# A four-stage network on one core: one load of the points, an input in two loads, and first-head gating inside the state-space loop

**Trace summary.** How to read it: one execution, slowest core, us unless ns; L and a number is a source line. 1 busy time by engine, 2 the same in 40 slices (tenths; PEclk the granted TensorE clock), 3 DMA queues, 4 the chain that set the end, 5 groups by cost and what they waited for, 6 DMA issues and landing times. The chain is left out here.

```text
span 856.1 us, 18140 instructions
## 1 busy us (share of the span) xinstructions
PE 723.5 (85%) x6550; PEld 406.9 (48%) x6550; DVE 562.4 (66%) x1284; ACT 479.9 (56%) x635; POOL 285.0 (33%) x247
## 2 busy tenths in 40 slices
PE   6896888998789876899992977876599999999992
PEld 4565665576445554344441544545334444444441
DVE  3865679986676456677754675536766767676753
ACT  1564555524455633678771444453477878787871
POOL 0300046702010002455531213340344545666740
PEclk9999999999999995999996998899699999999996
DMA  6000530003343034111114348824322375412114
GB/s 200 1 1 1 212 158 1 1 1 96 100 137 94 6 126 148 32 45 44 45 33 131 101 118 255 233 80 154 127 68 89 127 257 192 143 64 69 64 51 160
DMA packets 55055, 84.80 MB, mean 99 GB/s; under 512 B 10516, under 2 KB 46612, under 8 KB 51764
## 3 DMA queue, kind: packets, MB, share of 16 engines
q1 hardware_dynamic: 47464, 66.91, 24.4%
q0 software_dynamic: 7072, 16.66, 6.0%
q10 hardware_dynamic: 432, 0.07, 0.0%
HBM read 58.58 MB, written 12.32 MB: 83 GB/s over the span
## 5 line engine op out<-in xcount | busy, mean ns | idle before, releaser
L2384 PE MATMUL psum<-ring,f_x_t 128*32 x432 | 197.3, 600 | 1.2 <-DVE f_x_t L2181 1.2
L2388 PE MATMUL psum<-f_w_up,f_x_t 128*32 128x512 f32 x864 | 197.7, 600 | 0.0
L2187 DVE COPY f_w_up<-ring 128x2048 f32 x108 | 131.6, 1220 | 10.1 <-issue 9.5
L2284 ACT ACTIVATE f_w_down<-ring 128x1024 f32 x108 | 108.4, 1057 | 0.0
L2409 PE MATMUL psum<-ring,f_gated_t 128*32 x432 | 102.1, 379 | 1.7 <-issue 1.7
L2413 PE MATMUL psum<-f_w_down,f_gated_t 128*32 128x256 f32 x1296 | 102.8, 379 | 0.0
L2388 PE MATMUL psum<-h,f_x_t 128*32 128x512 f32 x216 | 99.5, 604 | 0.0
L2388 PE MATMUL psum<-x,f_x_t 128*32 128x512 f32 x216 | 97.9, 596 | 0.0
L2384 PEld LDWEIGHTS psum<-ring,f_x_t 128*32 128x32 f32 x432 | 43.4, 110 | 109.6 <-issue 109.6
L2078 POOL DMA_INDIRECT rows_out<-f_y,f_to_row x36 | 64.6, 1794 | 88.8 <-DVE f_y L2203 50.7
L2069 POOL DMA_INDIRECT f_xs<-rows_in,f_from_row x54 | 73.4, 1359 | 35.8 <-PE psum L2372 15.9
(11 more groups left out here) (300 smaller groups left out, 1549.8 us busy)
## 6 DMA issues: line engine op xcount, KB each, us to landing
ring<-in_f_experts SPq DMA_DIRECT2D x24, 1536.0 KB, 7.7
a_stack_q<-a_parts SPq DMA_DIRECT2D x96, 64.0 KB, 2.0
a_stack_k<-a_parts SPq DMA_DIRECT2D x96, 64.0 KB, 2.0
rows_in<-h SPq DMA_DIRECT2D x4, 1024.0 KB, 10.8
ring<-rows_out SPq DMA_DIRECT2D x8, 512.0 KB, 5.6
earlier_y<-f_y POOLq DMA_DIRECT2D x18, 128.0 KB, 3.3
f_earlier_y<-earlier_y POOLq DMA_DIRECT2D x18, 128.0 KB, 3.2
ring<-in_a_wqkv SPq DMA_DIRECT2D x2, 768.0 KB, 4.2
```

The lines of the kernel that those rows point to most:

```text
L2187: dve.tensor_copy(w_up[tile, q % 2], k.ring[:, bass.ds(at[tile - 1], 2 * CT * CHUNK)]).then_inc(s_uv, 1)
L2284: act.activation(w_down[:, tile - 1, q % 2, :], k.ring[:, bass.ds(at[tile - 2] + 2 * CT * CHUNK, CHUNK // P * C)], ACT.Copy).then_inc(s_da, 1)
L2384: pe.matmul(psum[0:QUARTER, 2 * b + side, :], x_t[:, b, t, 0:QUARTER], k.ring[:, bass.ds(at + start, CHUNK)], start=first, stop=final, til ...
L2388: last = pe.matmul(psum[rows, 2 * b + side, :], x_t[:, b, t, rows], w_up[tile, b][:, start:start + CHUNK], start=first, stop=final, tile_p ...
```

**Starting point.**

- median of 3 runs: 861.62 us (860.15 to 863.77)
- profiled execution, its own time: 857.79 us
- its span in the profile: 856.1 us
- mean granted TensorE clock: 0.941 of full speed
- busy PE / DVE / ACT / POOL: 723.5 / 562.4 / 479.9 / 285.0 us
- `deformable_conv`, last operation ends: 93.6 us
- `selective_scan`, last operation ends: 193.7 us
- its loop, first to last scan begins: 119.15 to 173.92 us

**Reference program.**

```python
def _L0_conv_ref(x, ...):
    out = relu(group_norm(conv(x, w1)))            # 256 -> 64 channels
    om = conv(out, w_off, pad=1) + b_off           # offsets and mask of 9 taps
    sampled = bilinear_sample(out, py, px) * mask
    out = relu(group_norm(einsum(sampled, w2)))
    return relu(group_norm(conv(out, w3)) + x)

def _L1_conv_ref(x, ...):                          # x is _gn of the block above
    x_ssm, res, gate = split(silu(in_proj_w @ x + in_proj_b), 3)
    xf = silu(depthwise_conv(x_ssm))
    score = real(w) + 1.3 * imag(w)                # w: Mobius map of each pixel's point
    perm = argsort(score)                          # per head
    x_h = xf[perm]; dt, B_t, C_t = (dbc_w @ xf + dbc_b)[perm]; dt = softplus(dt)
    # 8 states of each of 2 heads:
    h = exp(dt * A) * h + dt * B_t * x_h;  y = sum(h * C_t) + D * x_h
    y = y[argsort(perm)]
    y = y * silu(gate) + res                       # gate, res: silu applied above
    return silu(out_proj_w @ y + out_proj_b)
```

**Change tried.** In the first function the Mobius coefficients and the points are one load, the input is two loads (images 0 and 2, then 1 and 3) each with a semaphore of its own, TensorE spreads the scores behind the convolution, VectorE forms the ranks after its last sampling piece instead of after the first, VectorE takes five of the eight tiles of the last affine and ScalarE three, and ScalarE does a one-element Silu ahead of its three.

In the second function one product (res, first tile, first half) and two turned residuals run before the dt/B/C product's second half; VectorE copies those two residuals and forms the first scan input from PSUM; two of the four row copies come after the first scan; TensorE unpermutes the first head as two late tasks of the loop; ScalarE scales xf of the first head by D at steps 13 and 15; GpSimd adds, gates and adds res for the first head at steps 20 to 30; behind the loop only the second head is unpermuted and gated by VectorE. PSUM banks and waits follow.

```diff
         self.steps = 0
 
     def load_points(self, act, k):
-        act.dma_start(self.mobius[:], k.dram["mobius"]).then_inc(self.s_in, 16)
-        act.dma_start(self.z[:], k.dram["z"]).then_inc(self.s_in, 16)
+        act.dma_start(self.points[:], k.dram["points"]).then_inc(self.s_in, 16)
 
     def load_tables(self, sp, k):
         sp.dma_start(self.before[:], k.dram["before"]).then_inc(self.s_tables, 16)
...
         HALF = TAPS * CB // 2
         PAIR_LOADS = 2 * KT
         FIRST_ORDER = (0, 2, 4, 1, 3, 5)
+        BY_VECTOR = (0, 2, 4, 6, 7)
         MIX_AFTER = {2: 4, 4: 5, 6: 6, 7: 7}
 
...
-            sp.dma_start(x[:], k.dram["x"]).then_inc(s_x, 16)
+            for i in range(PAIRS):
+                sp.dma_start(x[:].rearrange("p t b n -> p (t b) n")[:, i::PAIRS, :],
+                             k.dram["x"].rearrange("p t b n -> p (t b) n")[:, i::PAIRS, :]).then_inc(s_x[i], 16)
             for dst, src in ((pair, k.dram["pair"]), (gn64, k.dram["gn64"])):
                 sp.dma_start(dst[:], src).then_inc(s_gn, 16)
...
             sampling(0)
-            order.rank(dve)
             distances(2)
             mask_hats(1)
...
             sampling(5)
+            order.rank(dve)
             statistics(1)
             g2.partition_moments(dve)
...
             dve.wait_ge(g4.s_affine, g4.READY)
-            for i in range(0, CT * B, 2):
+            for i in BY_VECTOR:
                 dve.tensor_scalar(k.h[:].rearrange("p t b n -> p (t b) n")[:, i, :],
                                   k.x1[:].rearrange("p t b n -> p (t b) n")[:, i, :],
...
             g4.deviation(act)
+            act.activation(scratch[:], g4.var[:, 0:1], ACT.Silu)
             act.wait_ge(g4.s_affine, g4.READY)
-            for i in range(1, CT * B, 2):
+            for i in range(CT * B):
+                if i in BY_VECTOR:
+                    continue
                 act.activation(k.h[:].rearrange("p t b n -> p (t b) n")[:, i, :],
                                k.x1[:].rearrange("p t b n -> p (t b) n")[:, i, :], ACT.Identity,
...
                 pe.matmul(psum[0:CB, SPARE_BANK, 0:CT * CB], w1[:, 0, :], w1[:].rearrange("p t c -> p (t c)"), start=True, stop=True)
-            pe.wait_ge(s_ident, 16)
-            order.spread(pe, psum[:, SCORE_BANK, :], k.ident_sb[:])
-            pe.wait_ge(s_x, 16)
             for i in range(PAIRS):
+                pe.wait_ge(s_x[i], 16)
                 for t in range(CT):
                     for h, channels in enumerate((lower, upper)):
                         last = pe.matmul(psum[channels, y_banks + i, 0:N], w1[:, t, :], x[:, t, PAIRS * h + i, :],
                                          start=(t == 0), stop=(t == CT - 1), tile_position=(0, channels.start))
                 last.then_inc(s_c1, 1)
+            pe.wait_ge(s_ident, 16)
+            order.spread(pe, psum[:, SCORE_BANK, :], k.ident_sb[:])
             square_identity(pe, k, psum[:, SPARE_BANK, :], 4)
             pe.wait_ge(s_gn, 16 * 2)
             g1.group_mean(pe, psum[:, 4, 0:2 * PAIRS], pair[:])
...
-        ROW_BANKS = {(0, 0): 6, (0, 1): 7, (1, 1): 1, (1, 0): 3}
+        ROW_BANKS = {(0, 0): 7, (1, 1): 1, (0, 1): 4, (1, 0): 5}
         ROW_ORDER = ((0, 0), (1, 1), (0, 1), (1, 0))
         DT_BANK, LATE_BANK = 2, 3
-        X1_BANKS = (3, 2, 3, 2)
-        UN_BANKS = (6, 5, 4, 7)
-        UN_ORDER = (0, 2, 1, 3)
-
-        LATE = [("x", 0), ("x", 1)] + [(i, half) for i in (4, 5, 2, 3) for half in range(2)]
+        X1_BANKS = (5, 7, 2, 3)
+        X1_ORDER = (2, 3, 0, 1)
+        X1_EARLY = 2
+        EARLY, EARLY_BANK = (2, 0), 6
+        UN_BANKS = {2: 6, 3: 5}
+
+        LATE = [("x", 0), ("x", 1)] + [(4, 0), (4, 1), (2, 1), ("y", 0), (5, 0), ("y", 1), (5, 1), (3, 0), (3, 1)]
+        SCALE_AT = (13, 15)
+        GATE_AT = {20: (0, 0), 22: (0, 1), 24: (0, 2), 26: (1, 0), 28: (1, 1), 30: (1, 2)}
+
+        def taken(kind, half):
+
+            return LATE.index((kind, half)) - 1
+
+        def gates_taken(half):
...
 
-            for i in range(STEPS):
+            def gate_first_head(half, step):
+
+                cols = columns(half)
+                if step == 0:
+                    pool.wait_ge(s_xd, half + 1)
+                    pool.wait_ge(s_lateo, taken("y", half))
+                    if half == 0:
+                        pool.wait_ge(s_u, S * 2 - 1)
+                    pool.tensor_tensor(y[:, 0, cols], xf[:, 0, cols], y_scan[:, 0, cols], ALU.add).then_inc(s_yp, 1)
+                if step == 1:
+                    pool.wait_ge(s_gate, gates_taken(half))
+                    pool.wait_ge(s_yp, 3 * half + 1)
+                    pool.tensor_tensor(y[:, 0, cols], y[:, 0, cols], gate[:, 0, cols], ALU.mult).then_inc(s_yp, 1)
+                if step == 2:
+                    pool.wait_ge(s_earlyo, 1)
+                    pool.wait_ge(s_lateo, taken(2, 1))
+                    pool.wait_ge(s_yp, 3 * half + 2)
+                    pool.tensor_tensor(y[:, 0, cols], y[:, 0, cols], res[:, 0, cols], ALU.add).then_inc(s_yp, 1)
+
+            pool.wait_ge(s_xpo, 1)
+            for i in range(1, STEPS):
                 h, half = i // S // 2, i // S % 2
                 if i % S == 0:
                     pool.wait_ge(s_xpo, 2 * h + half + 1)
-                pool.wait_ge(s_dtb, i + 1)
+                pool.wait_ge(s_dtb, i)
                 if i >= DEEP:
                     pool.wait_ge(s_scan, i - DEEP + 1)
                 pool.tensor_tensor(u[:, i % DEEP, :], dtb[:, i % DEEP, :], x_perm[:, h, columns(half)],
                                    ALU.mult).then_inc(s_u, 1)
+                if i in GATE_AT:
+                    gate_first_head(*GATE_AT[i])
 
         @block.vector
...
+                i = X1_ORDER[n]
+                dve.wait_ge(s_x1t, n + 1)
+                dve.tensor_copy(k.t[:, 2 * i:2 * i + 2, :].rearrange("p a n -> p (a n)"), psum[:, X1_BANKS[n], :]).then_inc(s_x1o, 1)
+
+            for i in range(X1_EARLY):
+                take_residual(i)
             dve.wait_ge(s_dbc, 1)
             W = HEADS * (2 * S + 1)
...
 
-            for n, (h, half) in enumerate(ROW_ORDER):
+            def take_parts(n):
+                h, half = ROW_ORDER[n]
                 dve.wait_ge(s_rp, n + 1)
                 dve.tensor_copy(parts[:, h, columns(half)], psum[0:3 * QROWS, ROW_BANKS[h, half], :]).then_inc(s_parts, 1)
+
+            take_parts(0)
+            take_parts(1)
+            dve.wait_ge(s_bdt, 1)
+            dve.wait_ge(s_xpo, 1)
+            dve.tensor_tensor(u[:, 0, :], x_perm[:, 0, columns(0)], psum[:, LATE_BANK, :], ALU.mult).then_inc(s_u0, 1)
 
             def times_c(i):
...
+                else:
+                    dve.wait_ge(s_u, i)
                 if i >= DEEP:
                     dve.wait_ge(s_cm, i - DEEP + 1)
                 dve.tensor_tensor_scan(state[:, i % DEEP, :], psum[:, i % 2, :], u[:, i % DEEP, :], 0.0,
                                        ALU.mult, ALU.add).then_inc(s_scan, 1)
+                if i == 0:
+                    take_parts(2)
+                    take_parts(3)
                 if i >= 1:
                     times_c(i - 1)
             times_c(STEPS - 1)
 
             dve.wait_ge(s_lateo, len(LATE) - 2)
             dve.wait_ge(s_gate, CT * 2)
-            for n, pair in enumerate(UN_ORDER):
+            for n, pair in enumerate(UN_BANKS):
                 h, cols = pair // 2, columns(pair % 2)
                 dve.wait_ge(s_un, n + 1)
...
                 act.wait_ge(s_late, task + 1)
                 if kind == "x":
                     act.activation(x_perm[:, 1, columns(half)], psum[:, LATE_BANK, :], ACT.Copy).then_inc(s_xpo, 1)
+                elif kind == "y":
+                    act.activation(y_scan[:, 0, columns(half)], psum[:, LATE_BANK, :], ACT.Copy).then_inc(s_lateo, 1)
                 else:
                     target = (res if kind < 2 * CT else gate)[:, kind % CT, columns(half)]
...
+                act.wait_ge(s_x1t, n + 1)
+                act.activation(k.t[:, 2 * i:2 * i + 2, :].rearrange("p a n -> p (a n)"), psum[:, X1_BANKS[n], :], ACT.Copy).then_inc(s_x1o, 1)
+
+            part, half = EARLY
+            act.wait_ge(s_early, 1)
+            act.activation(res[:, part % CT, columns(half)], psum[:, EARLY_BANK, :], ACT.Silu,
+                           bias=w.b_in[:, part:part + 1]).then_inc(s_earlyo, 1)
+            for i in range(1, STEPS):
                 act.wait_ge(s_bdt, i + 1)
-                if i >= DEEP:
-                    act.wait_ge(s_u, i - DEEP + 1)
+                if i > DEEP:
+                    act.wait_ge(s_u, i - DEEP)
                 act.activation(dtb[:, i % DEEP, :], psum[:, DT_BANK, :], ACT.Copy).then_inc(s_dtb, 1)
                 if late_out(i) is not None:
                     take_late(late_out(i))
+                if i in SCALE_AT:
+                    cols = columns(SCALE_AT.index(i))
```

(134 more changed lines are left out.)

17 lines of the change are left out of this document (10 added, 7 removed).

**Forecast.** The kernel was taken as a chain of stages, savings in the first two reaching the end whole, the loop bound by VectorE. Terms: -6.3 + 1.3 + 2.0 - 2.4 = -5.4 us, so 856.3 us, range 851.5 to 860.5.

**Effect.** The kernel now needs 1.0% less time.

| | before | after |
|---|---|---|
| median | 862.69 us of 4 runs (860.15 to 864.56) | 853.42 us of 4 runs (851.11 to 856.95) |
| ratio to before | | 0.9898, interval 0.9852 to 0.9944 |
| the same kernel measured again, beside other runs of before | 865.22 us of 11 | 852.37 us of 6, ratio 0.9858, 0.9823 to 0.9893 |
| profiled execution, its own time; span | 857.79; 856.1 us | 852.43; 850.7 us |
| mean granted TensorE clock | 0.941 | 0.933 |

The kernel became about 1% faster. The profiled pair differs by only 5.4 us, the medians by 9.3. The following table divides each profiled span at places that both kernels have.

The account below looks back on a forecast made before the run.

Parts of the forecast that it names:

- Start: First function up to the first group mean: scores, convolution and spread reordered, group mean near 11.2 instead of 16.03 us, -4.8 us.
- The rank reduction: First function: 1.21 us leaves the path on which ScalarE waits, -1.2 us, perhaps 0.3 us more from less GpSimd traffic.
- The front of the second function: Second function ahead of the loop: added TensorE products and ScalarE's xf copies stand before the exponential, +2.0 us.
- nothing gained: First scans: VectorE's first scan input saves a hand-over, but two late copies then stand before the second scan.
- each of two turned residuals: Front of the second function: each takes 1.04 us and stands before the second dt/B/C product.
- the early product: Front of the second function: a quarter of the 7.10 us, standing before the second dt/B/C product.
- the preloaded table: Front of the second function: the +2.0 us was forecast notwithstanding this table, which got no figure of its own.
- the two copies ahead of the exponential: Front of the second function: ScalarE takes two tiles of the turned xf before the exponential, part of the +2.0 us.
- The loop: Steps 20 to 30: six more GpSimd operations, 3.75 against 3.42 us per two steps, about 0.3 us five times, +1.3 us.
- The end: Behind the loop: two gatings instead of four let the output projection start near 182.1 instead of 184.49 us, -2.4 us.

**Why the prediction was right in time and direction, and where its sum was off.**

**Main cause.** The kernel became 1% faster (0.9898 of before, 0.9852 to 0.9944) through its first function, which begins the second 7.9 us earlier, at 86.80 instead of 94.70 us. With that function alone changed and the second left as before, the kernel took 851.12 us against 863.48 (ratio 0.9869, 0.9822 to 0.9915), as much as the whole change. Within that function two things shorten it: the first group mean comes 5.20 us earlier and the sampling behind it takes 2.72 us less. The direction held, and so did the time: 856.3 us forecast (861.62 - 5.4 is 856.2), range 851.5 to 860.5, measured 853.42. The forecast's sum for both functions, -5.4 us, was too small: the profiles show -9.4 us there, the medians -9.3 and, measured again, -12.9.

**Start, forecast -4.8 us, measured -5.20.** TensorE no longer waits for the pixel scores before the first convolution, the points land at 3.00 instead of 6.62 us, and the first group mean comes at 10.83 instead of 16.03 us. In other profiles of kernels with the same start it came between 9.61 and 10.82 us, so 0.4 us is no error. But the forecast gave weight to each of the two changes of loads, and each proved needless beside the other: with the points in two loads the group mean came at 10.02 us, with the input in one load at 10.58 us. In both the points had still landed early, at 3.22 and 3.02 us, and TensorE's order was the new one; which of the two carries the gain isn't shown.

**The rank reduction, forecast -1.2 to -1.5 us, measured -2.72.** The forecast took the reduction's own 1.21 us off the path and up to 0.3 us for less GpSimd work beside the sampling. This is the term most mis-sized within the first function. The reduction made ScalarE late, TensorE waited 2.35 us, and its granted clock then fell: 5.20 us at a mean of 0.67 for the work that took 3.60 us at 1.00 after the change. With the reduction put back the loss was 2.67 us; with eight identity squares filling TensorE's wait the clock stayed at 1.00 and 1.31 us of it were gone, although the reduction and GpSimd's one-hot work beside it stayed. In this stretch the clock fell in both profiles with the wait of 2.35 us and in none of the twelve with 1.23 us or less. The forecast had no term for the clock, though the profile of before has it at 0.67 from 33.60 to 38.80 us.

**The front of the second function, forecast +2.0 us, measured -0.25 at the third scan.** This step failed, in size and sign. The forecast meant it for all that stands before the softplus exponential, but that came 0.17 us earlier behind the begin (14.69 instead of 14.86), not 2.0 later. Between there and the third scan it forecast nothing gained, and that was nearly so: the first scan came 1.34 us earlier, as VectorE now forms the first scan input and two row copies come behind that scan, and the second scan, behind those copies, lost 1.10 of it. How the +2.0 comes out of its parts isn't worked out. It charged 1.04 us for each of two turned residuals; but the row with that time has 8 transposes, which is two tiles, and one tile of 4 took 0.60 us. It charged a quarter of 7.10 us, 1.8 us, for the early product, though TensorE had waited 1.43 and 0.72 us there for xf, so that the added work fell into waits. These are the rows of before:

```profile
103.28 1.94 PE L1127 MATMUL psum<-w_dbc,xf 128*128 128x34 f32 x16 [1.43 <-ACT xf L1032]
...
106.84 1.97 PE L1127 MATMUL psum<-w_dbc,xf 128*128 128x34 f32 x16 [0.72 <-ACT xf L1032]
...
181.89 1.04 PE L1210 MATMUL psum<-ident_sb,x 128*128 128x128 f32 x8
```

With the product moved away the second half of the dt, B and C product began 0.07 us earlier. It gave the preloaded table no figure: without it that product began 0.84 us later. Of the forecast only the two copies ahead of the exponential were right: with the exponential put ahead of them (first scan 22.22 instead of 23.11 us behind the begin) it came 0.74 us earlier.

**The loop, forecast +1.3 us, measured +1.20.** The sum is right by luck. The forecast put six GpSimd operations of 1.25 us on eleven steps, 0.3 us more for every two steps, five times; that makes 1.5 to 1.7 us, not 1.3. The 20th to 32nd scan lost 2.03 us. With all six operations behind the loop that stretch fell from 22.59 to 21.05 us, so they cause 1.5 of it, about what the forecast's own figures give. The other 0.5 are two late tasks that now fall on these steps: a product of the gate takes ScalarE two operations (0.69 and 0.63 us) ahead of its copy of dt*B, GpSimd waits 1.26 us for that copy, and the steps take 1.92 and 1.99 us even with GpSimd's six operations gone. Against this stands a gain of 0.83 us between the third and 20th scans, which the forecast didn't have either. Its 0.35 us, a step of 2.07 us that became 1.71, is one of those two tasks gone from there, so this part was moved and not gained. The step of 2.13 us that became 1.72 held a table load of ScalarE:

```profile
131.64 1.28 ACT L1075 ACT_TABLE_LOAD   x1
```

After the change the Silu of the early product has that load ahead of the loop. (Where the clock fell early in the loop, that step took 1.97 to 1.99 us all the same.) That these are the causes is read from the traces; no run moved the gate tasks or the load by themselves. The price of one operation isn't its share of an average slack either: GpSimd's product was ready 0.7 us before its scan, and a lone operation of 1.27 us delayed the scan by about 0.5 us in three cases (steps of 2.25, 2.13 and 2.26) and not at all in a fourth, whereas one every second step, once GpSimd was late, cost 0.26 (1.97 and 1.72 in turn).

**The end, forecast -2.4 us, measured -2.44.** The number is right, the reason only in part. The forecast let two gatings instead of four bring the output projection forward, and it begins 7.97 instead of 10.57 us behind the last scan. But before the change TensorE didn't wait for a gating there: from 174.29 us on it had no gap up to the projection at 184.49 and did four unpermutes and four turned residuals. After the change two of each are gone from there, and what the projection waits for last, 0.69 us, is ScalarE's copy of a turned residual.

**The second function as a whole.** Its -1.5 us (98.43 instead of 99.92) is a pair of profiles at full clock up to the last scan. The clock can hide it: the old function took 102.20 us in another profile, with a stretch at 0.50. The new one, unaltered, stands in seven profiles: 98.42 and 98.43 us at full clock up to the last scan, and 99.94 to 100.13 in the five where the clock fell. The times don't show a gain of the second function either: 0.9869 with the first alone, 0.9898 and 0.9858 with both. That it gains is argued from the profiles, not shown by the times.

**The rest.** It took 661.5 us before and 665.5 after. Its code is the same, and in all fourteen profiles it took 659.3 to 669.0 us. In this pair the first attention stage took 114.9 us before and 118.6 after, at a mean clock of 0.97 and 0.94; in the stretch of 5 us with the lowest clock after, this was

```profile
235.20:240.20 5.00, 5.00 (x32) 2.65 (x31) 1.70 (x3) 2.03 (x4) 1.03 (x2) 0.50 0.27 67
```

and before, at the same place of the stage,

```profile
244.60:249.60 5.00, 4.96 (x58) 2.92 (x56) 3.33 (x7) 3.52 (x5) 1.03 (x2) 1.00 0.29 71
```

So the spans of one pair of profiles, 5.4 us apart, agree with the forecast's 5.4 only by chance.

**Two further versions.** Logarithm and exponential ahead of the copies, the last tasks reordered, and GpSimd's operations moved gave 849.48 us, ratio 0.9838 (0.9812 to 0.9864), against 0.9898 and 0.9858 of the changed kernel. The intervals overlap, so that it is faster than the changed kernel isn't shown by the times; at the places that were changed, its first scan comes 0.89 us and its output projection 1.02 us earlier. The other, with GpSimd's operations later still, had the shortest second function, 95.63 us, and a ratio of 0.9826 (0.9786 to 0.9866).

**What to carry to other kernels.**

Where an engine waits before TensorE's work, read the granted clock of the stretch behind the wait along with the durations: an operation of 1.2 us on the path cost 2.7 us. Count the instructions of a row (x8) before its time is taken as the price of one call, and charge work put on an engine only beyond the wait that it fills. When a loop's tasks are put in a new order, look at what each costs the engine that feeds the loop: here a late task of two ScalarE operations took the delay of a scan with it when it was moved. Judge a gain of a few microseconds stage by stage and in several profiles; unaltered code varied by 10 us in 665.

**What the runs showed of the hardware that wasn't expected.**

TensorE's clock fell to the level of 1.2 GHz in both profiles in which TensorE waited 2.35 us before the products of the samples, and in none of the twelve in which it waited 1.23 us or less there. At the second half of the dt, B and C product it isn't so plain: of the fourteen profiles, the clock fell around it in three with a wait (0.67, 0.72 and 1.22 us) and in two without, but not in the profile of before, with a wait of 0.72 us, nor in eight without one. Which executions meet such a fall can't be told from these runs.

VectorE and GpSimd held each other up when VectorE read two operands in SBUF and GpSimd read SBUF too: 1.64 instead of 0.69 us and 1.67 instead of 1.27 us behind the loop; and GpSimd's four one-hot operations took 6.11 us beside VectorE's sampling but 3.67 us behind it. Beside the scans, which read one operand from PSUM, GpSimd's multiplication kept its 1.27 us and the scan its 1.22. The Trainium skill, page "SBUF — State Buffer", section "SBUF: two separate sides", calls the ports shared by VectorE and GpSimd an exclusive lock, held for the whole instruction, also for a VectorE operation with two SBUF inputs against a GpSimd operation that reads SBUF. By that rule each of the two waits for the other's end; the trace agrees, within 0.15 us, for the pair behind the loop: 1.27 us from the end of VectorE's operation at 174.81 is 176.08 us where GpSimd's ended at 175.93, and 0.69 us from there is 176.62 where VectorE's next ended at 176.49.
